# Row-grouped message products, and one-hots that change engines, in a two-layer graph network kernel

## The chip, the cores and the metric

One Trainium2 chip, one of its cores. The metric is device time in microseconds (us) from the start to the end of the program; smaller is better. The engines named below are TensorE (PE, with PEld its weight loads), VectorE (DVE), ScalarE (ACT), GpSimd (POOL) and SyncE (SP), which here only issues transfers.

## The reference, cut to what matters

3125 nodes of 256 features, 50,000 edges sorted by destination, 64 features and one weight for each edge.

```
# layer 1
agg = segment_sum(edge_weight[:, None] * x[src], dst)          # 3125 x 256
x   = layernorm(x + relu(agg @ K + b0))
# layer 2
m_in = concat([x[src], x[dst], edge_attr], axis=1)             # 50000 x (256 + 256 + 64)
m    = relu(m_in @ eW1 + eb1) @ eW2 + eb2                      # eW1 576 x 512, eW2 512 x 256
agg  = segment_sum(m, dst)
h    = relu(concat([x, agg], axis=1) @ nW1 + nb1) @ nW2 + nb2
x    = layernorm(layernorm_gamma_beta(x + h) + x)
```

Everything is float32.

## The kernel before, in words

Edges come in 392 tiles of 128. Because edges are sorted by destination, the destinations of a tile lie in a narrow window of nodes. The program has four stages, one after the other.

**First: neighbour sums of layer 1.** x @ K is computed first and stored (xk). The first 188 tiles are *dense tiles*: for each a product `lw.T @ kr` adds weights into a matrix M. `lw` is a one-hot over 128 columns (the low seven bits of the source); `kr` is a one-hot over 250 to 400 columns (high bits of the source combined with the place of the destination in its window), times the edge weight. DVE makes `kr` in one instruction (`key_rows`, L588), ACT makes `lw` in two: `Square` of (column minus number) into `sq` (`square`, L662) and `Relu(1 - square)` (`low`, L667). The product is L750, DVE adds it to M (L608). The other 204 tiles, in 51 steps of four, make messages (products L771: four products of 32 rows each, on four row groups of the array), and POOL scatters each tile's 128 messages by indirect transfers into three tables in memory (L830). Dense tiles are spread over the first 36 of these steps by a written-out order (`dense_at`). ACT copies the messages out (L686). After the steps M is turned and multiplied by xk (L781, L792).

**Second: the heads.** Seven chunks of nodes are loaded, summed over the tables, and normalized (DVE, POOL, ACT). For each of 25 node blocks PE transposes the block and makes A = x @ eW1[0:256] and B = x @ eW1[256:512], each 128 x 512, in the order of `ab_ops`: A blocks with B blocks between them, then the rest of B (L1406). ACT copies every one out of PSUM (`evacuated`, L1336), SP stores them. DVE clears the sums (L1264, 10.7 us) meanwhile. POOL starts to gather rows of A when all A are stored; SP loads windows of B when all B are stored.

**Third: the loop over 392 tiles.** For each tile, `prod(t)` (L1421, L1430) is one product with 97 rows:

```
rows  0..31  one-hot of the destination in its window   x  32 rows of B
rows 32..95  the edge features                          x  eW1[512:576]
row  96      ones                                       x  eb1
```

128 x 512 in PSUM, in one of six banks. DVE adds the gathered A rows (`join`, L1281), ACT applies relu (L1367), PE adds the tile up by destination (`sums`, L1441: four tiles at once, each on its 32 columns of the array, from the one-hots `hot` of DVE, L1275), ACT copies that out (`evac`, L1373), PE transposes it (`turns`, L1447), DVE adds it into the sums (`add`, L1299). For ACT's one-hot of `prod`: `square` (L1351) and `pick` (L1359), for each window. SP issues for every four tiles one transfer of destinations (`dst_rows`, L1128), one of features (`features`, L1136) and the windows of B (L1173): two in tiles 0 to 255, where two tiles share a window, four in tiles 256 to 391. Each product of fp32 shows in the trace as two passes (two MATMUL records).

The order of PE is written out: at step s it issues `prod(s + 5)`, then `sums` that are due, then `turns`. The tiles of one `sums` call, and when things are due:

```
sums_at.setdefault(sum_tiles[4 * o + 3][r] + 1, []).append((o, r))
evac_at.setdefault(last + 2, []).append(o)
turn_at.setdefault(last + 3, []).append(o)
add_at.setdefault(last + 3 + j, []).append(4 * o + j)
```

So in tiles 0 to 255 an octet is eight tiles, with two `sums` calls (its even and its odd tiles) and one `turns`; in tiles 256 to 391 an octet is four tiles, with one `sums` and one `turns`. DVE's order at step s: `join(s)`, `hots` if s is a multiple of 4, then the `add` that is due at s.

**Fourth: the update** with nW1, nW2 and both norms (L1523, L1537, L1547), bound by PE.

Of the kernel before, what the change touches and what calls it, by code (L numbers as in the profile page):

```python
# [33 lines left out]
P = 128  # L34
W = 64
# [15 lines left out]
def build(nc, a, out, n_nodes, n_tiles):  # L51
# [14 lines left out]
    LEAD = 8  # L66
# [29 lines left out]
    start_at = {w[0]: [b] for b, w in enumerate(sum_tiles)}  # L96
# [9 lines left out]
    CONST_STEPS = 11  # L106
# [19 lines left out]
    with ctx:  # L126
# [63 lines left out]
        nwin = sb(ctx, "nwin", [P, n_tiles])  # L190
# [33 lines left out]
        key = sb(first_layer, "key", [P, ND])  # L224
        nlo = sb(first_layer, "nlo", [P, ND])
# [26 lines left out]
        def message_tables(dve, s_tab, first_pass):  # L252
# [9 lines left out]
            if first_pass:  # L262
                step(dve.tensor_copy(mbase[:, :], first_b[:, :]))
# [3 lines left out]
            dve.tensor_scalar(nwin[:, :], mbase[:, :], pid[:, :], -1.0, ALU.add, ALU.mult)  # L267
# [72 lines left out]
        def neighbour_fast():  # L340
            st = ExitStack()
            with st:
# [42 lines left out]
                sq = sb(st, "sq_d", [P, 4, P])  # L385
# [9 lines left out]
                with nc.Block() as block:  # L395
# [57 lines left out]
                    def _(dve):  # L453
# [63 lines left out]
                        step(dve.scalar_tensor_tensor(nlo[:, :], src_i[:, :], float(P), sci[:, 0:ND], ALU.mult, ALU.subtract))  # L517
# [13 lines left out]
                        for a0, a1, wd in widths:  # L531
                            rel = relS if a1 <= DP else relD
                            ins = dve.scalar_tensor_tensor(key[:, a0:a1], src_h[:, a0:a1], float(wd), rel[:, a0:a1], ALU.mult, ALU.add)
                        step(ins)
                        step(dve.tensor_scalar(key[:, :], key[:, :], far[:, :], None, ALU.add))
# [83 lines left out]
                        for s in range(-4, 4 * NQD + 8):  # L619
# [3 lines left out]
                            for t in dense_at.get(s, []):  # L623
                                key_rows(t)
# [15 lines left out]
                    def _(act):  # L640
# [26 lines left out]
                        def low(t):  # L667

                            act.wait_ge(d_sq, t + 1)
# [27 lines left out]
                        for s in range(-4, 4 * NQD + 8):  # L697
                            k, j = s // 4, s % 4
                            for t in dense_at.get(s, []):
                                if t + 1 < ND:  # L700
                                    square(t + 1)
                                low(t)
# [336 lines left out]
        ab_ops = []  # L1039
        for b in range(NB):  # L1040
            ab_ops.append(("A", b))
            if b % 2 and b >= 3:
                ab_ops.append(("B", (b - 3) // 2))
        ab_ops += [("B", b) for b in range((NB - 3) // 2, NB)]
        assert sorted(ab_ops) == sorted([(z, b) for z in "AB" for b in range(NB)])
# [40 lines left out]
        def message_sum(first_pass):  # L1086
            st = ExitStack()
            with st:
                tag = "a" if first_pass else "b"
                lhs = sb(st, "lhs_m" + tag, [P, 4 * NQ, P])  # L1090
                rhs = sb(st, "rhs_m" + tag, [P, 8, HID])
                drow = sb(st, "drow_m" + tag, [SW, 4 * ND_Q, P], I32)
# [12 lines left out]
                with nc.Block() as block:  # L1105
                    @block.sync
                    def _(sp):
# [10 lines left out]
                        def edge_weights():  # L1118
                            for g in range(8):
                                sp.dma_start(rhs[SW:SW + EA, g, :], a["eW1"][2 * D:2 * D + EA, :]).then_inc(m_wc, 16)  # L1120
                                sp.dma_start(rhs[SW + EA:SW + EA + 1, g, :], a["eb1"]).then_inc(m_wc, 16)

                        def dst_rows(k):
                            t = 4 * k
                            q = t % (4 * ND_Q)
# [599 lines left out]
```

## Time and profile before

| what | value |
|---|---|
| median of 3 runs | 1377.42 us (1374.12 to 1382.03) |
| the profiled execution | 1375.27 us |
| its span, first to last instruction | 1373.4 us |
| PE busy | 1141.2 us (83%), x4757 |
| DVE busy | 779.0 us (57%), x2205 |
| ACT busy | 672.8 us (49%), x1668 |
| POOL busy | 769.5 us (56%), x649 |
| mean granted clock of PE | 0.933 |

Read it so: a busy share is an average over four stages with different limits, so it says little about what a change is worth. Each stage has to be read by itself: which engine has the least idle time in it, and what each engine's idle time waits for. The profiled execution took 1.9 us more than its span.

### The profile page before, as it was taken

Reading aid. Unit: us, or ns where it says so; the run is one execution under the profiler, and the core shown is the slowest. Engines: PE = TensorE matmul, PEld = TensorE weight load, DVE = VectorE, ACT = ScalarE, POOL = GpSimd, SP = SyncE. Lnnn points to the kernel's source line nnn. Section 1 sums busy time; section 2 is a strip of 40 time slices with the busy share of each in tenths; the row PEclk is TensorE's granted clock in tenths of the full one; section 3 lists DMA queues with packets and bytes.
Section 4 is the critical chain, followed back from the end, with each engine's and each line's share of the span. In section 5 each row is a group of like instructions: output and inputs, shape, how many; then the busy total and the mean of one; then the engine's idle time right before and its main releaser. Section 6 shows DMA issues by size and latency. Waiting matters only on the chain. (4 is left out here: it accounts for less than half of the span.)

```text
span 1373.4 us, 21415 instructions
## 1 busy us (share of the span) xinstructions
PE 1141.2 (83%) x4757; PEld 514.8 (37%) x4757; DVE 779.0 (57%) x2205; ACT 672.8 (49%) x1668; POOL 769.5 (56%) x649
## 2 busy tenths in 40 slices
PE   5477777777889348879999999999999899699996
PEld 4344333333666213333222222222233333255654
DVE  8399889988433075305555555555566566233454
ACT  2356445444233124436776677777787787111011
POOL 0188888888888410063676776777666563213222
PEclk9779889889999769999999999999999999899998
DMA  9778777767887488285888888888998885000000
GB/s 343 246 122 139 123 119 127 115 102 122 123 122 112 68 278 281 111 295 150 255 256 254 254 251 266 265 263 260 272 272 261 242 267 173 26 23 24 25 16 32
DMA packets 134057, 242.15 MB, mean 176 GB/s; under 512 B 23492, under 2 KB 72005, under 8 KB 133148
## 3 DMA queue, kind: packets, MB, share of 16 engines
q0 software_dynamic: 62512, 136.01, 43.0%
q1 hardware_dynamic: 70444, 94.28, 22.6%
q10 hardware_dynamic: 960, 10.35, 1.9%
q8 instruction: 43, 0.70, 0.2%
q14 instruction: 98, 0.80, 0.2%
HBM read 184.00 MB, written 56.56 MB: 175 GB/s over the span
## 5 line engine op out<-in xcount | busy, mean ns | idle before, releaser
L1430 PE MATMUL ps_p_ma<-rhs_ma,lhs_ma 97*128 97x512 f32 x784 | 406.5, 629 | 33.9 <-DVE gatA L1281 17.0
L1208 POOL DMA_INDIRECT gatA<-A_scratch,sci x324 | 309.9, 956 | 202.1 <-PE ps_s_ma L1441 84.1
L830 POOL DMA_INDIRECT table_scratch<-msg_q,idx_q x204 | 333.2, 1633 | 83.9 <-issue 57.8
L1367 ACT ACTIVATE gatA<-gatA 128x512 f32<-128x512 f32 x324 | 200.4, 619 | 118.0 <-DVE gatA L1281 117.8
L1281 DVE TENSOR_TENSOR gatA<-ps_p_ma,gatA 128x512 f32<-128x512 f32 x324 | 214.8, 681 | 62.0 <-PE ps_p_ma L1430 61.6
L1430 PEld LDWEIGHTS ps_p_ma<-rhs_ma,lhs_ma 97*128 97x128 f32 x784 | 122.8, 191 | 273.1 <-issue 186.9
L750 PE MATMUL ps_k_d<-kr_d,lw_d 128*128 128x250 f32 (+3 forms) x376 | 147.7, 510 | 69.3 <-DVE M L608 35.6
L1299 DVE TENSOR_TENSOR M<-ps_s_ma,M 128x128 f32 x264 | 75.3, 285 | 133.5 <-PE ps_s_ma L1447 130.6
L1357 ACT ACTIVATE lhs_ma<-drow_ma,nwin 32x128 f32<-32x128 int32 (+1 forms) x264 | 116.1, 440 | 11.8 <-DMA drow_ma<-in_dst_row 11.7
L750 PEld LDWEIGHTS ps_k_d<-kr_d,lw_d 128*128 128x128 f32 x376 | 70.3, 217 | 123.0 <-ACT lw_d L672 68.8
L686 ACT COPY msg_q<-ps_m_q 128x1024 f32<-128x1024 f32 x51 | 51.6, 1012 | 126.0 <-DMA table_scratch<-msg_q,idx_q 70.7
L1441 PE MATMUL ps_s_ma<-gatA,hot_ma 128*32 128x512 f32 x648 | 101.7, 609 | 3.8 <-ACT gatA L1367 3.8
L1566 ACT ACTIVATE uT<-ps_z,nb 128x512 f32<-128x512 f32 (+1 forms) x28 | 18.0, 641 | 164.2 <-PE ps_z L1537 164.2
L1406 PE MATMUL ps_p_ma<-wab,aggd 128*128 128x512 f32 x200 | 93.3, 611 | 0.0
L1363 ACT ACTIVATE lhs_ma<-lhs_ma 32x128 f32<-32x128 f32 (+1 forms) x264 | 90.8, 344 | 0.4
L1275 DVE TENSOR_TENSOR hot_ma<-iota,relS 128x128 f32<-128x128 f32 x98 | 27.8, 285 | 106.2 <-PE ps_s_ma L1441 106.1
L792 PE MATMUL ps_g_d<-xkd,mt_d 128*128 128x256 f32 x300 | 76.1, 393 | 14.1 <-DVE aggd L617 10.0
L593 DVE TENSOR_SCALAR kr_d<-iotaK,key,w_c 128x250 f32<-128x250 f32 (+3 forms) x188 | 85.0, 474 | 3.2 <-PE ps_k_d L750 3.2
L1653 POOL TENSOR_TENSOR rstd<-vare,half 128x4 f32<-128x4 f32 (+1 forms) x14 | 14.5, 1033 | 125.1 <-DVE vare L1600 125.1
L1208 POOL DMA_INDIRECT wab<-A_scratch,sci x68 | 65.0, 956 | 29.3 <-issue 15.5
L665 ACT ACTIVATE sq_d<-iotaK,nlo 128x128 f32<-128x128 f32 x188 | 74.1, 394 | 0.0
L573 DVE SCALAR_TENSOR_TENSOR junk_q<-srow_q,src_c,tri 128x128 f32<-128x128 int32 x204 | 67.6, 343 | 0.0
(154 smaller groups left out, 1458.7 us busy)
## 6 DMA issues: line engine op xcount, KB each, us to landing
rhs_ma<-B_scratch SPq DMA_DIRECT2D x264, 64.0 KB
srow_q<-in_src_row SPq DMA_DIRECT2D x51, 256.0 KB, 4.1
lhs_ma<-in_eaT SPq DMA_DIRECT2D x98, 128.0 KB
table_scratch<-M ACTq DMA_DIRECT2D x3, 3328.0 KB, 16.0
win_q<-xk_scratch SPq DMA_DIRECT2D x204, 32.0 KB
A_scratch<-wts SPq DMA_DIRECT2D x25, 256.0 KB, 2.1
B_scratch<-wts SPq DMA_DIRECT2D x25, 256.0 KB, 4.1
drow_ma<-in_dst_row SPq DMA_DIRECT2D x98, 64.0 KB
```

Of the source, the lines that this page charges most:

```text
L593: dve.tensor_scalar(kr[:, t % 4, 0:n], iotaK[:, 0:n], key[:, t:t + 1], w_c[:, t:t + 1], ALU.is_equal, ALU.mult).then_inc(d_kr, 1)
L750: pe.matmul(ps_k[:, g % 2, 0:n], lw[:, t % 4, :], kr[:, t % 4, 0:n], start=t == dense_tiles[g][0], stop=t == dense_tiles[g][-1]).then_inc( ...
L792: pe.matmul(ps_g[:, 0:D], mt[:, u % 3, z * P:(z + 1) * P], xkd[:, c, :], start=c == 0, stop=c == KT - 1).then_inc(d_gm, 1)
L830: pool.indirect_dma_start(table[table_of[i]][:, :], bass.IndirectOffsetOnAxis(ap=idx[:, i % (4 * IQ):i % (4 * IQ) + 1], axis=0), msg[:, s, ...
L1208: pool.indirect_dma_start(gat(t), None, A_d[:, :], bass.IndirectOffsetOnAxis(ap=sci[:, t:t + 1], axis=0)).then_inc(m_gat[t % NGAT], 16)
L1281: dve.tensor_tensor(gat(t), ps_p[:, t % PB, :], gat(t), ALU.add).then_inc(m_join, 1)
L1357: act.activation(lhs[0:SW, q:q + n, :], drow[:, d:d + n, :], ACT.Square, bias=nwin[0:SW, t:t + 1]).then_inc(m_sq, n)
L1363: act.activation(lhs[0:SW, q:q + n, :], lhs[0:SW, q:q + n, :], ACT.Relu, bias=1.0, scale=-1.0).then_inc(m_pick, n)
L1367: act.activation(gat(t), gat(t), ACT.Relu).then_inc(m_relu, 1)
L1406: mm = pe.matmul(ps_p[:, i % PB, :], aggd[:, b, c * P:(c + 1) * P], (wa if z == "A" else wb)[:, c, :], start=c == 0, stop=c == 1)
L1430: pe.matmul(ps_p[:, t % PB, :], lhs[0:SW + EA + 1, t % (4 * NQ), :], rhs[0:SW + EA + 1, b % 8, :], start=True, stop=True).then_inc(m_prod, 1)
L1441: pe.matmul(ps_s[j * SW:(j + 1) * SW, o % 2, :], hot[:, t % (4 * NQ), :], gat(t), start=r == 0, stop=r == len(sum_tiles[4 * o]) - 1).then_ ...
```

## The change

**In the loop**, four tiles (a quad) are made together, and each tile's product is split into two: `feature`, 64 rows, and `picked`, 32 rows, on rows of the array that do not overlap. The row of ones is gone; its bias is added to B in the second stage. PE issues a quad in this order:

```
feature(0)  rows 0..63        feature(3)  rows 64..127
feature(1)  rows 0..63        picked(0)   rows 64..95     picked(2)  rows 96..127
picked(1)   rows 64..95       feature(2)  rows 0..63      picked(3)  rows 96..127
```

A quad is issued every fourth step, after the `sums` of that step. Banks are handed out by a list (`bank_of`, `bank_after`). ACT's `square` and `pick` work on 64 rows for a quad. SP issues two transfers of destinations and two of features for each quad.

**In the heads**, all A blocks come first, then all B. ACT copies A out; DVE copies B out and adds the bias eb1 in the same instruction, behind its clearing of the sums.

**In the dense tiles**, DVE makes the narrow one-hot times the weight (`low`), ACT makes the wide one in two instructions (`square`, `key_rows`).

```diff
-                        def key_rows(t):
-
-                            n = NB * dense_w[dense_of[t]]
+                        def low(t):
                             if t >= 4:
                                 dve.wait_ge(d_mm, t - 3)
-                            dve.tensor_scalar(kr[:, t % 4, 0:n], iotaK[:, 0:n], key[:, t:t + 1], w_c[:, t:t + 1],
-                                              ALU.is_equal, ALU.mult).then_inc(d_kr, 1)
+                            dve.tensor_scalar(lw[:, t % 4, :], iotaK[:, 0:P], low_c[:, t:t + 1], w_c[:, t:t + 1],
+                                              ALU.is_equal, ALU.mult).then_inc(d_lw, 1)
...
                         def square(t):
-                            if t >= 4:
-                                act.wait_ge(d_lw, t - 3)
-                            act.activation(sq[:, t % 4, :], iotaK[:, 0:P], ACT.Square, bias=nlo[:, t:t + 1]).then_inc(d_sq, 1)
...
+                            n = NB * dense_w[dense_of[t]]
                             if t >= 4:
                                 act.wait_ge(d_mm, t - 3)
-                            act.activation(lw[:, t % 4, :], sq[:, t % 4, :], ACT.Relu, bias=1.0, scale=-1.0).then_inc(d_lw, 1)
+                            act.activation(kr[:, t % 4, 0:n], iotaK[:, 0:n], ACT.Square, bias=nkey[:, t:t + 1]).then_inc(d_sq, 1)
+
+                        def key_rows(t):
+                            n = NB * dense_w[dense_of[t]]
+                            act.wait_ge(d_sq, t + 1)
+                            act.activation(kr[:, t % 4, 0:n], kr[:, t % 4, 0:n], ACT.Relu, bias=1.0, scale=-1.0).then_inc(d_kr, 1)
...
+        bank_of, bank_after, free = [0] * n_tiles, [0] * n_tiles, [(j, -1) for j in range(PB)]
+        for t in range(0, n_tiles, 4):
+            for j, (bank, last) in zip((0, 3, 1, 2), free[:4]):
+                bank_of[t + j], bank_after[t + j] = bank, last + 1
+            free = free[4:] + [(bank_of[t + j], t + j) for j in range(4)]
...
+        ab_ops = [(z, b) for z in "AB" for b in range(NB)]
...
-                            sp.dma_start(lhs[SW:SW + EA, q:q + 4, :], a["eaT"][:, t * P:(t + 4) * P].rearrange("f (j e) -> f j e", e=P)
+                            sp.dma_start(lhs[0:EA, q:q + 3, :], a["eaT"][:, t * P:(t + 3) * P].rearrange("f (j e) -> f j e", e=P)
                                          ).then_inc(m_ea[k % NQ], 16)
+                            sp.dma_start(lhs[EA:2 * EA, q, :], a["eaT"][:, (t + 3) * P:(t + 4) * P]).then_inc(m_ea[k % NQ], 16)
...
+                        if first_pass:
+                            for i in range(NB, 2 * NB):
+                                dve.wait_ge(n_ab, i + 1)
+                                if i == NB:
+                                    dve.wait_ge(n_ev, NB)
+                                    dve.wait_ge(m_wc, 16)
+                                dve.wait_ge(n_st[i % NR], 16 * (i // NR))
+                                dve.tensor_tensor(ring[:, i % NR, :], ps_p[:, i % PB, :], ebias[:, :], ALU.add).then_inc(n_ev, 1)
...
-                        def prod(t):
-                            b = sum_of[t]
-                            if t % 4 == 0:
-                                pe.wait_ge(m_ea[t // 4 % NQ], 16 * (t // 4 // NQ) + 16)
-                            if t == sum_tiles[b][0]:
-                                pe.wait_ge(m_win[b % 8], 16 * (b // 8) + 16)
-                                pe.wait_ge(m_pick, sum_tiles[b][-1] + 1)
-                            if t >= PB:
-                                pe.wait_ge(m_join, t - PB + 1)
-                            pe.matmul(ps_p[:, t % PB, :], lhs[0:SW + EA + 1, t % (4 * NQ), :], rhs[0:SW + EA + 1, b % 8, :],
-                                      start=True, stop=True).then_inc(m_prod, 1)
+                        def quad(k):
+                            t, q = 4 * k, 3 * (k % NQ)
+
+                            def free(j):
+                                if bank_after[t + j]:
+                                    pe.wait_ge(m_join, bank_after[t + j])
+
+                            def feature(j, start):
+                                rows, col = (slice(EA, P), q) if j == 3 else (slice(0, EA), q + j)
+                                return pe.matmul(ps_p[:, bank_of[t + j], :], lhs[rows, col, :], wea[rows, :], start=start, stop=not start)
+
+                            def picked(j, start):
+                                rows = slice((2 + j // 2) * SW, (3 + j // 2) * SW)
+                                u = places(k)[j % 2 % len(places(k))]
+                                return pe.matmul(ps_p[:, bank_of[t + j], :], lhs[rows, q + 1 + j % 2, :], win[rows, u % 8, :],
+                                                 start=start, stop=not start)
+
+                            pe.wait_ge(m_ea[k % NQ], 32 * (k // NQ) + 32)
+                            free(0)
+                            free(3)
+                            feature(0, True)
+                            feature(3, True)
+                            free(1)
+                            free(2)
+                            pe.wait_ge(m_pick, t + 4)
+                            for u in places(k):
+                                pe.wait_ge(m_win[u % 8], 32 * (u // 8) + 32)
+                            feature(1, True)
+                            picked(0, False).then_inc(m_prod, 1)
+                            picked(2, True)
+                            picked(1, False).then_inc(m_prod, 1)
+                            feature(2, False).then_inc(m_prod, 1)
+                            picked(3, False).then_inc(m_prod, 1)
...
-                        for t in range(PB - 1):
-                            prod(t)
+                        quad(0)
                         for s in range(n_tiles + 8):
-                            if s + PB - 1 < n_tiles:
-                                prod(s + PB - 1)
                             for o, r in sums_at.get(s, []):
                                 sums(o, r)
+                            if s % 4 == 0 and s // 4 + 1 < QT:
+                                quad(s // 4 + 1)
```

## Rows read from the trace of the kernel before

**Rows 1.** Stretches of us: length; PE, PEld, DVE, ACT, POOL busy; clock; DMA share; GB/s

```profile
100.00:200.00 100.00, 70.76 (x478) 39.40 (x478) 89.98 (x309) 53.70 (x177) 83.13 (x51) 0.88 0.79 129
...
618.00:970.00 352.00, 340.90 (x1142) 101.54 (x1142) 198.15 (x445) 246.82 (x548) 236.59 (x247) 0.99 0.82 247
970.00:1176.00 206.00, 184.21 (x687) 65.00 (x686) 118.30 (x304) 155.96 (x431) 117.18 (x123) 0.98 0.82 237
1176.00:1373.00 197.00, 176.13 (x541) 99.72 (x540) 75.40 (x232) 18.55 (x29) 49.56 (x35) 0.94 0.07 25
```

**Rows 2.** Groups by line, whole span: busy us, mean ns of one, idle before by releaser

```profile
L830 POOL DMA_INDIRECT table_scratch<-msg_q,idx_q x204 | 333.2, 1633 | 83.9 <-issue 57.8 <-ACT msg_q L686 13.5 <-DMA table_scratch<-msg_q,idx_q 9.2
...
L593 DVE TENSOR_SCALAR kr_d<-iotaK,key,w_c 128x250 f32<-128x250 f32 (+3 forms) x188 | 85.0, 474 | 3.2 <-PE ps_k_d L750 3.2
...
L665 ACT ACTIVATE sq_d<-iotaK,nlo 128x128 f32<-128x128 f32 x188 | 74.1, 394 | 0.0
...
L672 ACT ACTIVATE lw_d<-sq_d 128x128 f32<-128x128 f32 x188 | 56.3, 300 | 12.4 <-PE ps_k_d L750 11.6
...
L686 ACT COPY msg_q<-ps_m_q 128x1024 f32<-128x1024 f32 x51 | 51.6, 1012 | 126.0 <-DMA table_scratch<-msg_q,idx_q 70.7 <-PE ps_m_q L771 54.8
```

**Rows 3.** Timeline, end of second stage and start of the loop, PE: start, length, what

```profile
578.49 0.44 PE L1396 MATMUL ps_s_ma<-ident,M 128*128 128x128 f32 x2 [1.17 <-ACT M L1325]
578.77 29.35 PE L1406 MATMUL ps_p_ma<-wab,aggd 128*128 128x512 f32 x68
617.86 14.26 PE L1430 MATMUL ps_p_ma<-rhs_ma,lhs_ma 97*128 97x512 f32 x26 [9.74 <-DMA rhs_ma<-B_scratch]
```

**Rows 4.** Timeline of PE in the loop, one octet of eight tiles

```profile
724.69 0.66 PE L1447 MATMUL ps_s_ma<-ident,sst_ma 128*128 128x128 f32 x4
...
726.51 3.78 PE L1430 MATMUL ps_p_ma<-rhs_ma,lhs_ma 97*128 97x512 f32 x8 [0.30 <-DVE gatA L1281]
730.22 1.06 PE L1441 MATMUL ps_s_ma<-gatA,hot_ma 128*32 128x512 f32 x8
731.21 1.13 PE L1430 MATMUL ps_p_ma<-rhs_ma,lhs_ma 97*128 97x512 f32 x2
...
735.55 0.66 PE L1447 MATMUL ps_s_ma<-ident,sst_ma 128*128 128x128 f32 x4
```

**Rows 5.** Row-grouped products of the first stage: all of them, then one call

```profile
L771 PE MATMUL ps_m_q<-win_q,pick_q 32*128 32x256 f32 x408 | 42.7, 492 | 14.4 <-issue 11.1 <-ACT pick_q L678 3.3
...
453.50 0.71 PE L771 MATMUL ps_m_q<-win_q,pick_q 32*128 32x256 f32 x8
```

**Rows 6.** Timeline of PE, DVE and ACT, one octet of four tiles

```profile
1127.69 0.60 PE L1447 MATMUL ps_s_ma<-ident,sst_ma 128*128 128x128 f32 x4
1128.13 1.02 PE L1430 MATMUL ps_p_ma<-rhs_ma,lhs_ma 97*128 97x512 f32 x2
1128.50 0.29 DVE L1299 TENSOR_TENSOR M<-ps_s_ma,M 128x128 f32 x1 [2.22 <-PE ps_s_ma L1447]
...
1128.71 0.68 DVE L1281 TENSOR_TENSOR gatA<-ps_p_ma,gatA 128x512 f32<-128x512 f32 x1
1129.31 0.28 DVE L1299 TENSOR_TENSOR M<-ps_s_ma,M 128x128 f32 x1
1129.42 0.63 ACT L1367 ACTIVATE gatA<-gatA 128x512 f32<-128x512 f32 x1 [1.06 <-DVE gatA L1281]
...
1133.38 0.60 PE L1447 MATMUL ps_s_ma<-ident,sst_ma 128*128 128x128 f32 x4
```

**Rows 7.** POOL's gathers, all; then SP's issues and one of SP's waits, 970 to 1160

```profile
L1208 POOL DMA_INDIRECT gatA<-A_scratch,sci x324 | 309.9, 956 | 202.1 <-PE ps_s_ma L1441 84.1 <-issue 75.3 <-DMA A_scratch<-wts 42.8
...
987.40 3.71 SPq L1173 DMA_DIRECT2D rhs_ma<-B_scratch  x4
991.15 0.53 SPq L1136 DMA_DIRECT2D lhs_ma<-in_eaT  x1
...
SPq L1173 <- PE ps_p_ma L1430: 8.1, 19, 1.5
```

More of the change, by code:

```diff
@@ L262, in message_tables @@
             if first_pass:
+                for g in (2, 3):
+                    dve.tensor_scalar(pidn[g * SW:(g + 1) * SW, :], pid[g * SW:(g + 1) * SW, :], -1.0, float(g * SW), ALU.mult, ALU.add)
                 step(dve.tensor_copy(mbase[:, :], first_b[:, :]))
@@ L266, in message_tables @@
             dve.tensor_copy(mbase_i[:, :], mbase[:, :])
-            dve.tensor_scalar(nwin[:, :], mbase[:, :], pid[:, :], -1.0, ALU.add, ALU.mult)
+            for g in (2, 3):
+                rows = slice(g * SW, (g + 1) * SW)
+                dve.tensor_scalar(nwin[rows, :].rearrange("p (k j) -> p k j", j=2),
+                                  mbase[rows, :].rearrange("p (k j) -> p k j", j=4)[:, :, 2 * (g - 2):2 * (g - 2) + 2],
+                                  -1.0, pidn[rows, :], ALU.mult, ALU.add)
             dve.tensor_tensor(relS[:, 0:TA].rearrange("p (g j) -> p g j", j=2), dst_c[:, 0:TA].rearrange("p (g j) -> p g j", j=2),
@@ L1280, in join @@
                             dve.wait_ge(m_gat[t % NGAT], 16 * (t // NGAT) + 16)
[L1281 removed]
+                            dve.tensor_tensor(gat(t), ps_p[:, bank_of[t], :], gat(t), ALU.add).then_inc(m_join, 1)
                         at = {}
@@ L1341, in _ @@
                             norm(1)
-                            for i, (z, b) in enumerate(ab_ops):
-                                if z == "A" and b + 1 < NB:
+                            for b in range(NB):
+                                if b + 1 < NB:
                                     transposed(b + 1)
-                                evacuated(i)
-                                if z == "A" and b + 2 < NB:
+                                if b + 2 < NB:
                                     norm(b + 2)
+                                evacuated(b)
@@ L1365, in relu, with pick @@
+                        def pick(k):
+                            q = 3 * (k % NQ) + 1
+                            act.wait_ge(m_sq, 4 * k + 4)
+                            act.activation(lhs[2 * SW:P, q:q + 2, :], lhs[2 * SW:P, q:q + 2, :], ACT.Relu, bias=1.0,
+                                           scale=-1.0).then_inc(m_pick, 4)
                         def relu(t):
@@ L1373, in evac @@
                             act.copy(sst[:, :], ps_s[:, o % 2, :]).then_inc(m_ev, 1)
-                        for b in range(NS):
-                            if sum_tiles[b][0] < LEAD:
-                                square(b)
-                                pick(b)
+                        for k in range(2):
+                            square(k)
+                            pick(k)
                         for s in range(n_tiles + 8):
                             if s < n_tiles:
-                                for b in start_at.get(s + LEAD, []):
-                                    square(b)
+                                ahead = s % 4 == 0 and s // 4 + 2 < QT
+                                if ahead:
+                                    square(s // 4 + 2)
                                 relu(s)
-                                for b in start_at.get(s + LEAD, []):
-                                    pick(b)
+                                if ahead:
+                                    pick(s // 4 + 2)
                             for o in evac_at.get(s, []):
```

105 lines of the change are left out of this document (50 added, 55 removed).

## The prediction

> **What bounds the kernel now.** I read the stretches first, then the groups by line, then timelines of the stages that the change touches. The stretches [rows 1] show that no one engine bounds the kernel. In the first stage (100 to 200 us) POOL is busy 83 of 100 us. Its scatters took 1.63 us each with 57.8 us of plain issue gaps over 204 of them, so about 1.9 us a scatter; it waited for ACT's messages 13.5 us in all, and no wait for DVE is among its main ones [rows 2]. DVE at 90 us of 100 looks like a bound and isn't one: the scatters bound this stage. In the loop (618 to 1176 us) PE is busy 97% and then 89%. In the last 197 us nothing is touched by the change.
>
> A busy PE in the loop isn't yet a PE bound. The timeline shows a chain that closes over one octet [rows 4, 6]: transposes (T) on PE, 0.81 us later the first `add` on DVE, 0.21 later a `join` of 0.68, a relu of 0.63, the `sums` call (S), products, and T again. One octet takes 10.86 us in tiles 0 to 255 (724.69 to 735.55) and 5.69 us in tiles 256 to 391 (1127.69 to 1133.38). So what counts is what lies on PE between the join and the next T, not only how much PE work there is.
>
> **Products in row groups.** A pass of 512 columns takes 0.43 us (29.35 us for 68) [rows 3]. Does the array run row groups at one time? The nearest rows are the four 32-row products of the first stage: eight passes of 256 columns, 0.22 us each if one followed the other, together 1.7 us, took 0.71 [rows 5]; four at once is what fits. `sums`, on column groups, does eight passes of 512 columns in 1.06 us, not 3.4 [rows 4]. Both have groups of one width. The quad mixes 64 rows with 32, which no row shows. I bound it from both sides. If any groups that don't overlap run together, a quad is three slots of two passes, 3 x 0.86 = 2.58 us, plus 0.11 for the first weight load, which isn't hidden after another kind of product (1.13 against 1.02 us for a single product after S and after T [rows 4, 6]), plus 0.09 to drain at its end: 2.78 us. If groups of unlike width wait for each other, it is: feature 0 with 3, then 1: 1.83; picked 0 with 2, then 1: 1.83 and a drain; feature 2 and picked 3 alone, 0.97 each, with drains; in all 5.9 us. Today four products take four slots, 3.4 us and the waits between.
>
> The trace leans a little to the worse side: when S follows a product or the other way round, the next start comes 1.06 us after a product's, while products in a row come 0.93 apart (3.78 for four, with the last one's tail) [rows 4]. The Trainium skill, TensorEngine Tiling (Array Packing), Key Properties, says that a change of tiling mode, not only of tile, drains TensorE; 64 x 128 and 32 x 128 are two modes there. By it the quad would be the 5.9 us case. The Trainium skill, TensorE: Matmul & The Clock Gate, Part 3, gives each instruction a mask of row strips and lets strips that don't conflict overlap; by it the quad would be 2.78.
>
> Full-height products overlap with every group, so their drains can't tell an exchange of widths from a plain conflict of rows. I take 2.78, the value nearest to the rows that have groups.
>
> **Tiles 0 to 255.** From T's start: `add` 0.81, join of tile 3 of the octet's first quad 1.02 to 1.70. The next quad's first slot needs that join's bank: it starts at 1.85. DVE goes on with 0.60 a join and 0.20 an `add` or `hots` [rows 6]: the join of tile 5 ends at 3.50, and slot two, which needs it, starts at 3.65 and slot three ends, drained, at 5.5. Then both S calls (now neighbours, 1.86 us), at 7.4; then the other quad, 2.78; T at 10.2. Against 10.86 now that is -0.66 an octet, -21 us over 31 octets. So three slots for four bring only a quarter of their 1.7 us, because PE waits for banks. Ends: POOL's gathers take 0.956 + 0.30 each (75.3 us of issue gaps [rows 7]), 10.05 an octet: -25 us. If picked products must let the 64-row product before them drain, 0.1 to 0.2 a quad comes on top: -14. I take -18.
>
> **Tiles 256 to 391.** From T's start the join ends at 1.70, relu ends at 2.36, S starts at 2.45, ends at 3.44, the quad 2.78 more: T at 6.22. Today only some of the next products stand between S and T, because PE issues them one by one; the quad puts all of them there. +0.53 for each of 34 octets: 34 x 6.22 = 211 us. The stretch now takes 206 us and not 34 x 5.69 = 194, as it has stalls of about 12 us; with four quads of windows ahead instead of two, I expect most of these gone: +6. SP is the other end: for four tiles it issues four windows in 3.71 us, then features in 0.53, then destinations [rows 7], and in 190 us it waited only 8.1 us for the windows' release. It is nearly full at 5.7 us, and the change gives it two more transfers, at 0.5 each: 6.5 us a quad, 34 x 6.5 and 4 for the late weight loads = 225: +19. SP is some quads ahead when this part starts, so half of it shows: I take +12. PE idles 2 us of 6.2 there, and its clock may fall at times (it was granted 0.88 in a stretch in which PE was 71% busy [rows 1]): +3, between 0 and +14.
>
> **Heads.** Now PE waits 1.17 us for ACT's norm every second block [rows 3] and still has 17 B blocks left at 578.77. With A first each block is 2 transposes and 4 passes, 1.9 us, and ACT has one copy less for every second of them. At most these 12 waits go, 14 us, as the rest is PE's own work; the node chunks still have to arrive and be summed first, so I take 10, and the heads end near 598 instead of 608.1. DVE's B copies (0.68 like a join) lie under the 1.72, and its 10.7 us clearing is over before. Between heads and loop lie 9.74 us of store and window load [rows 3]; the first quad needs a second window, +1. Sum -9 (-13 to -2).
>
> **Dense tiles.** The wide one-hots have 305 columns on average. On ACT 0.8 ns a column (1012 ns at 1024, 300 at 128 [rows 2]) adds 0.14 us to each of 376 instructions, 53 us over some 270; ACT was busy 54 of 100 [rows 1], so 74. Its messages waited 70.7 us for scatters to land, that is, they are early, and hide this. If they didn't, it would cost up to 10. DVE loses under half of its 85 us, off the path. Scatters may get a little shorter with a freer DVE; they are 1.63 on average. I take -2 (-15 to +10), and +0.5 for four small instructions in the set-up.
>
> **Sum** against the profiled execution: -9 - 18 + 12 + 3 - 2 + 0.5 = -13.5, so 1375.3 - 13.5 = 1361.8. The median of the runs lies 2.1 above the profiled one: 1364.
>
> **Rivals.**
> - *Mixed widths wait for each other* (ends slower). The quad is 5.9 us: per octet of eight 16.5 instead of 10.86, +175; per octet of four 9.4 instead of 5.69, +113 net of the stalls; heads and rest -10. 1655. It decides early: 0.17 us more on each of 98 quads already takes the gain, so from a quad of about 2.95 us. For: the drains above and the page's rule. Against: the groups of one width overlap completely. 0.2.
> - *The gain is eaten by SP and by the join chain.* Tiles 0 to 255 give -14, the rest +19 or more with the clock, heads -5: within 0.5% of 1377. 0.2.
> - *SP or ACT sets a slower pace*: +26 in the last 34 octets, clock +10, ACT late for messages +10, against -14 and -9: about 1395. 0.1.
> - The forecast, 1350 to 1375: 0.5, of which nearly all is below 1370.5. A larger gain than -30 would need POOL's floor and SP's lead at once; it is within the last bit.
>
> 0.5% (7 us) is about what can be told from no change. Faster 0.5, same 0.2, slower 0.3. The range leaves out the first rival: 1340 to 1398.
>
> **What would show it.** In the trace after: `feature` and `picked` passes starting within 0.05 us of each other, quad starts to quad end 2.8 us (or 5.9); T to T 10.2 and 6.2 to 6.5 us; PE idle with DVE's join or ACT's relu as releaser where it had 97%; SP without waits after 970; first loop product near 608; 1.9 us a scatter as before. I'm wrong if the last scatter moves by over 5 us, or if PE's busy share in the loop stays at 97% with the octet shorter than 10.

## The result and the profile after

The changed kernel took **2034.5 us** (median of 4 runs, 2031.2 to 2036.0), the kernel before 1377.2 (median of 4, 1374.1 to 1382.0): ratio 1.477, 95% interval 1.472 to 1.481. It is 48% slower; the forecast was 1364, with a range of 1340 to 1398. The profiled execution of the changed kernel has a span of 2029.4 us, 656 more than before.

Stretches of the changed kernel, with columns as in rows 1: a part of the first stage, then the loop from the first octet's transposes to tile 256, and from there to its last ones.

```profile
100.00:200.00 100.00, 75.29 (x462) 40.44 (x462) 81.32 (x299) 67.84 (x166) 82.49 (x50) 0.83 0.80 126
646.45:1362.16 715.71, 677.75 (x1562) 195.02 (x1561) 188.06 (x420) 211.03 (x391) 230.64 (x242) 0.64 0.42 119
1362.16:1828.57 466.41, 401.44 (x961) 122.52 (x961) 121.01 (x309) 136.69 (x273) 118.12 (x124) 0.63 0.36 103
```

The same two stretches of the kernel before, cut at the same octets:

```profile
637.38:964.60 327.22, 316.54 (x1080) 92.62 (x1081) 185.53 (x420) 232.16 (x513) 230.08 (x241) 1.00 0.85 258
964.60:1172.38 207.78, 187.51 (x689) 66.34 (x689) 121.16 (x309) 159.73 (x443) 121.09 (x128) 0.98 0.83 241
```

The first stretch is 30 octets of eight tiles: 23.86 us each instead of 10.91. The second is 34 octets, nearly all of four: 13.7 instead of 6.1. DVE and POOL do the same work as before in it. PE stays busy, 95% and then 86%, but at a granted clock of 0.64 and 0.63, where it had 1.00 and 0.98. Everything lies in the loop: its two stretches are 647 us longer, the fill ahead of the first transposes takes 42.3 us instead of 19.5, and the first product that waits for a window starts 13.7 earlier; in sum 656.

The groups by line (busy us, mean ns of one) show where PE's time is, with the feature products (64 rows), the picked products (32 rows) and the sums:

```profile
L1454 PE MATMUL ps_p_ma<-wea_ma,lhs_ma 64*128 64x512 f32 x784 | 483.8, 985 | 46.4 <-DVE gatA L1303 31.7 <-DVE wab L1303 7.5 <-DMA win_ma<-B_scratch 6.4
L1459 PE MATMUL ps_p_ma<-win_ma,lhs_ma 32*128 32x512 f32 x784 | 441.0, 876 | 0.0
L1487 PE MATMUL ps_s_ma<-gatA,hot_ma 128*32 128x512 f32 x648 | 176.3, 1060 | 53.4 <-ACT gatA L1391 47.7 <-ACT wab L1391 5.7
...
L831 POOL DMA_INDIRECT table_scratch<-msg_q,idx_q x204 | 329.6, 1616 | 85.6 <-issue 59.3 <-ACT msg_q L687 13.2 <-DMA table_scratch<-msg_q,idx_q 12.2
```

The last row answers to the first of [rows 2]: the first stage is as before.

The timeline of PE over two quads of one octet tells the rest. The first quad is 1005.62 to 1017.17, the second 1020.75 to 1027.66:

```profile
1005.62 3.92 PE L1454 MATMUL ps_p_ma<-wea_ma,lhs_ma 64*128 64x512 f32 x6 [1.25 <-DVE wab L1303]
1009.47 3.78 PE L1459 MATMUL ps_p_ma<-win_ma,lhs_ma 32*128 32x512 f32 x6
1013.17 2.07 PE L1454 MATMUL ps_p_ma<-wea_ma,lhs_ma 64*128 64x512 f32 x2
1015.18 2.07 PE L1459 MATMUL ps_p_ma<-win_ma,lhs_ma 32*128 32x512 f32 x2
...
1020.75 2.97 PE L1454 MATMUL ps_p_ma<-wea_ma,lhs_ma 64*128 64x512 f32 x6
1023.65 1.98 PE L1459 MATMUL ps_p_ma<-win_ma,lhs_ma 32*128 32x512 f32 x6
1025.56 1.12 PE L1454 MATMUL ps_p_ma<-wea_ma,lhs_ma 64*128 64x512 f32 x2
1026.61 1.12 PE L1459 MATMUL ps_p_ma<-win_ma,lhs_ma 32*128 32x512 f32 x2
1027.66 0.66 PE L1493 MATMUL ps_s_ma<-ident,sst_ma 128*128 128x128 f32 x4
```

Products of one width run together: the six passes of 32 rows (three products) that start at 1023.65 take 1.91 us, two slots. Products of unlike width don't: the lone feature product follows at 1025.56 and takes 1.05, then the lone picked one 1.05. The two use rows 0 to 63 and rows 96 to 127, and two banks, and neither takes the other's result, so only the widths are left to keep them apart. That is six slots where the forecast has three. The first quad has the same order at half clock, 11.55 us. The granted clock is the third number from the end in these stretches: the first quad, and the second quad from 1023.65 on with its transposes:

```profile
1005.62:1017.17 11.55, 11.55 (x16) 3.11 (x16) 3.82 (x9) 5.28 (x10) 0.00 (x0) 0.50 0.28 86
...
1023.65:1028.30 4.65, 4.65 (x15) 1.67 (x14) 0.00 (x0) 0.00 (x0) 3.74 (x4) 1.00 0.72 195
```

0.50 is 1.2 GHz, 1.00 is 2.4. The engine isn't idle while it goes at half clock. It had idled for 1.25 us ahead of this first quad; but before the first transposes, from 604.14 to 636.65, it issued nothing but quads, was busy for all of the 32.51 us, and had 0.50 throughout. In both octets looked at (from 636.65 and from 1017.17) the clock is 0.50 through the sums, whose products use all 128 rows, and rises after them, in the next quad's first products.

The heads, last products and first of the loop, answering to [rows 3]:

```profile
589.62 6.17 PE L1430 MATMUL ps_p_ma<-wab,aggd 128*128 128x512 f32 x14
596.57 1.13 PE L1454 MATMUL ps_p_ma<-wea_ma,lhs_ma 64*128 64x512 f32 x4 [0.78 <-DVE wts L1289]
604.14 1.19 PE L1454 MATMUL ps_p_ma<-wea_ma,lhs_ma 64*128 64x512 f32 x1 [6.45 <-DMA win_ma<-B_scratch]
```

The heads end at 595.8 instead of 608.1, and the loop goes on at 604.14 instead of 617.86.

### The profile page after: what moved, and what is told of

It reads as the page before. It is cut to its first block and busy times, and to the rows that moved or that the text cites. A ratio compares the mean times of both kernels' runs of the same rounds, so it can differ in the third digit from the quotient of the medians.

```text
span 2029.4 us, 22421 instructions
## 1 busy us (share of the span) xinstructions
PE 1750.7 (86%) x5541; PEld 684.9 (34%) x5541; DVE 776.6 (38%) x2232; ACT 667.1 (33%) x1345; POOL 767.9 (38%) x649
## 3 DMA queue, kind: packets, MB, share of 16 engines
q1 hardware_dynamic: 82636, 93.75, 15.7%
## 5 line engine op out<-in xcount | busy, mean ns | idle before, releaser
L1454 PE MATMUL ps_p_ma<-wea_ma,lhs_ma 64*128 64x512 f32 x784 | 483.8, 985 | 46.4 <-DVE gatA L1303 31.7
L1459 PE MATMUL ps_p_ma<-win_ma,lhs_ma 32*128 32x512 f32 x784 | 441.0, 876 | 0.0
L1454 PEld LDWEIGHTS ps_p_ma<-wea_ma,lhs_ma 64*128 64x128 f32 x784 | 142.4, 285 | 380.0 <-issue 316.9
L1459 PEld LDWEIGHTS ps_p_ma<-win_ma,lhs_ma 32*128 32x128 f32 x784 | 129.1, 249 | 298.3 <-issue 298.3
L1487 PE MATMUL ps_s_ma<-gatA,hot_ma 128*32 128x512 f32 x648 | 176.3, 1060 | 53.4 <-ACT gatA L1391 47.7
L668 ACT ACTIVATE kr_d<-iotaK,nkey 128x250 f32<-128x250 f32 (+3 forms) x188 | 102.2, 544 | 29.5 <-PE ps_k_d L751 28.4
L1391 ACT ACTIVATE wab<-wab 128x512 f32<-128x512 f32 x68 | 42.1, 628 | 157.6 <-DVE wab L1303 157.0
L673 ACT ACTIVATE kr_d<-kr_d 128x250 f32<-128x250 f32 (+3 forms) x188 | 83.2, 443 | 0.0
L1487 PE MATMUL ps_s_ma<-wab,hot_ma 128*32 128x512 f32 x136 | 68.1, 1060 | 11.4 <-ACT wab L1391 5.7
L1380 ACT ACTIVATE lhs_ma<-drow_ma,nwin 64x256 f32<-64x256 int32 (+1 forms) x132 | 55.5, 444 | 52.5 <-DMA drow_ma<-in_dst_row 50.1
```

The lines of the kernel that those rows point to most:

```text
L668: act.activation(kr[:, t % 4, 0:n], iotaK[:, 0:n], ACT.Square, bias=nkey[:, t:t + 1]).then_inc(d_sq, 1)
L673: act.activation(kr[:, t % 4, 0:n], kr[:, t % 4, 0:n], ACT.Relu, bias=1.0, scale=-1.0).then_inc(d_kr, 1)
L1391: act.activation(gat(t), gat(t), ACT.Relu).then_inc(m_relu, 1)
L1454: return pe.matmul(ps_p[:, bank_of[t + j], :], lhs[rows, col, :], wea[rows, :], start=start, stop=not start)
L1459: return pe.matmul(ps_p[:, bank_of[t + j], :], lhs[rows, q + 1 + j % 2, :], win[rows, u % 8, :], start=start, stop=not start)
L1487: pe.matmul(ps_s[j * SW:(j + 1) * SW, o % 2, :], hot[:, t % (4 * NQ), :], gat(t), start=r == 0, stop=r == len(sum_tiles[4 * o]) - 1).then_ ...
```

## Experiments

The theory after this reading has two parts: unlike widths wait for each other, and besides, PE's clock falls when its products use few of the 128 rows, although it is busy. Its rival is one cause alone, the exchanges of width, whose waits would pull the clock down as idle time might. The order of products in quads was a third suspect.

### 1. Widths sorted

The changed kernel with a quad's products in another order:

```
-  features 0, 3, 1; picked 0, 2, 1; feature 2; picked 3
+  features 0, 3, 1, 2; picked 0, 2, 1, 3
```

> The changed kernel with its quad sorted by width: features 0, 3, 1, 2, then picked 0, 2, 1, 3; everything else the same. Theory 1 (products on groups of unlike width wait for each other and drain): one change of width a quad instead of three, 3 + 2 slots, so about 4.7 us at the full clock where the changed kernel takes 5.9; no picked pass starts before the last feature pass has ended. With the clock as low as in the changed kernel about 1850 us. Rival (only rows in conflict wait, and the changed kernel's cost is the clock alone): picked 2 and 0 start while feature 1 or 2 still runs, three slots, 2.8 us at the full clock.

Measured: 1758.2 us, 276 less than the changed kernel and 92 less than the 1850 expected. Two exchanges of width a quad are gone, and with them one of six slots: features 1 and 2 share rows, so the features take three, the picked products two. PE over a whole quad at full clock, then its transposes:

```profile
969.41 3.15 PE L1454 MATMUL ps_p_ma<-wea_ma,lhs_ma 64*128 64x512 f32 x8
972.49 1.99 PE L1459 MATMUL ps_p_ma<-win_ma,lhs_ma 32*128 32x512 f32 x8
974.41 0.66 PE L1493 MATMUL ps_s_ma<-ident,sst_ma 128*128 128x128 f32 x4
```

The quad takes 5.00 us where the changed kernel's takes 5.92, not the rival's 2.8. The four picked products, in two slots, take 1.92 us. The same work cost 1.91 and 1.05 in the changed kernel, where the fourth came after an exchange. So the exchanges are shown. The two stretches of the loop:

```profile
643.62:1165.55 521.93, 471.68 (x1562) 149.56 (x1560) 188.31 (x420) 211.02 (x391) 229.22 (x241) 0.79 0.57 162
1165.55:1554.22 388.67, 323.68 (x962) 110.59 (x961) 121.15 (x309) 136.55 (x273) 119.50 (x126) 0.68 0.43 126
```

As an estimate, PE's busy time times the clock falls from 434 to 373 us in the first and from 253 to 220 in the second: 94 us, one slot for each of 98 quads. Most of the rest of the 276 is the clock, which the expectation left as it was and which went from 0.64 to 0.79. It is still not 1.00, an octet takes 17.4 us, and the kernel is 28% slower than before.

### 2 and 3. The kernel before with fewer rows

Full order, waits and counts of the kernel before; only the height of each message product is cut, from 97 rows to 32 and to 64 (edge features and bias are left out; at 64 rows half of the features stay in).

```
-  pe.matmul(..., lhs[0:SW + EA + 1, ...], rhs[0:SW + EA + 1, ...])
+  pe.matmul(..., lhs[0:SW, ...], rhs[0:SW, ...])       # second kernel: 0:64
```

> The kernel before with each loop product cut to its first 32 of 97 rows (edge features and bias are left out of the sum): the same number of passes, one after the other, as long as before. Theory A (the clock is lowered when few rows of the array work, however busy the engine is): granted clock in the loop under 0.8 where it was 0.99, time over 1550 us. Rival B (the clock falls because PE idles while it waits for joins): PE waits no more than before, so the clock stays near 0.99 and the time within 1365 to 1395.

> The kernel before with each message product cut from 97 rows to 64 (edge features and bias left out); instructions, order and waits as before. The 32-row form of this ran the whole loop at a granted clock of 0.50 with PE busy 100 of 100 us, 1788 us. Theory A (the clock falls when few rows work): 64 rows lie between; if half of the array is enough, the loop stays at 1.00 and the time at 1377; if not, the clock lies at 0.5 to 0.9 and the time at 1450 to 1788. Rival (the fall came from something else than the number of rows, such as the data): no difference from the kernel before, 1377.

Measured: 1788.0 and 1786.7 us. The loop of the 32-row kernel, then of the 64-row one:

```profile
620.00:1577.00 957.00, 957.00 (x1800) 292.04 (x1800) 312.29 (x733) 403.52 (x971) 353.58 (x370) 0.50 0.48 142
```

```profile
620.00:1577.00 957.00, 957.00 (x1800) 292.21 (x1798) 312.09 (x733) 402.69 (x968) 353.65 (x370) 0.50 0.48 142
```

PE is busy 957 of 957 us and gets 1.2 GHz for all of it; with 97 rows it got 2.4 GHz in the same program. There is no exchange of widths between message products and no idle time here, so the rival falls: the height of the products alone halves the clock. 64 rows are no better than 32. An octet of eight takes 19.31 us and one of four 10.3. No run has a height between 64 and 97 rows, and none changes the values alone and leaves the rows, so whether the rows themselves or what is multiplied on them decides isn't shown.

The Trainium skill, TensorE: Matmul & The Clock Gate, Part 1, says that the gate watches how busy PE is and releases the throttle when it is active. Here page and measurement differ if busy is read as the profile's busy share; the measurement decides.

### 4. Quad order without row groups

The kernel before, products of 97 rows, but issued four at a time after the sums, as the changed kernel does:

```
-  if s + PB - 1 < n_tiles:
-      prod(s + PB - 1)
   sums(...)
+  if s % 4 == 0 and s + 4 < n_tiles:
+      for t in range(s + 4, s + 8):
+          prod(t)
   turns(...)
```

> The kernel before with its 97-row products issued four at a time every fourth step, as the changed kernel issues its quads. Theory (the closed chain from transposes over add, join, relu and sums sets the octet): 11.5 us an octet in tiles 0 to 255 where it was 10.9, 7.1 where it was 5.7 in the last 34, about 1430 us in all. Rival (PE's work alone sets it): no change, 1377. If idling on its own lowers the clock (rival B), the granted clock in the last 34 octets falls under 0.9.

Measured: 1403.2 us, 26 more than before and 27 less than the theory's 1430. The stretches, tiles 0 to 255 and most of the rest:

```profile
631.13:950.49 319.36, 294.00 (x1081) 105.22 (x1080) 185.61 (x420) 232.10 (x513) 228.63 (x241) 1.00 0.86 264
977.37:1200.32 222.95, 162.52 (x613) 66.71 (x612) 108.08 (x277) 139.86 (x388) 102.09 (x108) 0.97 0.66 193
```

The order costs nothing in octets of eight: 10.65 us instead of 10.91, with the clock at 1.00, so the theory's 11.5 was wrong there. It costs 1.35 in each octet of four (7.04 instead of 5.69 where nothing stalls), as the theory had it. A few of these take 8.74, at a clock of 0.80 (1128.70 to 1137.44). The clock of the stretch is 0.97 with PE 73% busy, so rival B's fall under 0.9 didn't come. The transposes and sums of one octet of 7.04 show why it is longer:

```profile
1137.44 0.60 PE L1447 MATMUL ps_s_ma<-ident,sst_ma 128*128 128x128 f32 x4
1139.95 1.06 PE L1441 MATMUL ps_s_ma<-gatA,hot_ma 128*32 128x512 f32 x8 [1.91 <-ACT gatA L1367]
```

All four products are out before the transposes, so PE has nothing to fill the 1.91 us until `add`, join and relu are done, and all products of the next quad follow the sums.

### 5 to 8. The heads, the dense tiles, and both

The kernel before with only one of the two other parts of the change, then with both (twice).

```
heads:  ab_ops = [(z, b) for z in "AB" for b in range(NB)];  B blocks: dve.tensor_copy instead of act.copy
dense:  kr (wide) by act Square(bias=-key), Relu;  lw (narrow) by dve is_equal, mult w
```

> The kernel before with the two other parts of the change: all A blocks before all B blocks with B copied out by DVE (a plain copy, the bias stays in the product), and the wide one-hots of the dense tiles on ACT. By the prediction's terms -9 to -10 and -2: about 1365 us; the trace of the changed kernel has the first loop product 13.7 us earlier, which would give 1363. Rival (the earlier start is given back in the loop, where gathers and joins wait): within 3 us of 1377.

> The kernel before with the new heads only (blocks of A first, B copied by DVE). Theory: the heads carry nearly all of what heads and dense tiles gave together (16 us): 1362 to 1367 us. Rival (half of it came from the dense tiles): 1368 to 1372 us.

> The kernel before with the exchange of one-hots in the dense tiles only. Theory: the scatters bound that stage, DVE is off the path: 1373 to 1377 us. Rival (a freer DVE shortens the scatters or the waits for one-hots): 1366 to 1371 us. Rival (ACT gets too full): 1380 us and more.

| | us, median | ratio to before, 95% interval |
|---|---|---|
| heads alone | 1361.2 | 0.988 (0.981 to 0.994) |
| dense tiles alone | 1373.1 | 1.000 (0.997 to 1.003) |
| both | 1360.3 | 0.988 (0.985 to 0.991) |
| both, again | 1359.7 | 0.990 (0.987 to 0.993) |

The heads carry the gain, 13 us, a little more than the 7 to 12 their theory had (1362 to 1367); the dense exchange gives nothing that can be told. The window load behind the heads also got shorter, as in the changed kernel (with both parts, first run):

```profile
600.34 14.78 PE L1427 MATMUL ps_p_ma<-rhs_ma,lhs_ma 97*128 97x512 f32 x26 [7.10 <-DMA rhs_ma<-B_scratch]
```

7.10 us instead of 9.74. It comes with the heads: 6.90 with the heads alone, 10.23 with the dense tiles alone.

### 9. Groups of one width, three slots

The row groups laid out so that every slot uses all rows and a quad has one change of width. For this the picked products move to four groups of 32, and the windows too.

```
-  free(0); free(2); features 0, 3, 1; picked 0, 2, 1; feature 2; picked 3
+  free(0); free(2); feature(0), feature(2)      # rows 0:64 and 64:128
+  free(1); free(3); feature(1), feature(3)
+  picked(0..3)                                  # rows 32*j : 32*j + 32, all at once
```

> The changed kernel with groups of one width at a time: features 0 with 2 and 1 with 3 on the two 64-row halves, then the four picked products at once on the four 32-row quarters. A quad is three slots with one exchange of width, about 2.9 us at full clock. Theory A (unlike widths wait for each other, and the clock falls when few of the 128 rows work at a time): all rows work in every slot here, the loop's clock is 0.95 or more, an octet of 8 tiles takes 10.0 to 10.6 us, one of 4 tiles 6.0 to 6.6, the kernel 1345 to 1380 us. Rival B (the clock goes by the rows of a single product, however many run at once): the loop's clock stays at 0.65 to 0.75, and the kernel takes 1550 to 1650 us.

Measured: 1651.4 us, outside both theories. PE was busy only 337 of 571 us in tiles 0 to 255, at a clock of 0.79, with waits of up to 9.3 us: the queue that loads its operands was the bound. Waits of this kernel over the whole span:

```profile
PEld ps_p_ma L1445 <- DMA lhs_ma<-in_eaT: 260.4, 55, 9.5
...
PE ps_p_ma L1445 <- DMA lhs_ma<-in_eaT: 231.1, 45, 9.3
```

I had doubled the bytes of the windows (each went to two groups). A quad's transfers on SP, with one issue of two windows:

```profile
805.06 8.59 SPq L1184 DMA_DIRECT2D win_ma<-B_scratch  x2
```

From tile 256 on, where no window is doubled, its clock is 0.94:

```profile
1220.89:1449.85 228.96, 163.46 (x909) 55.30 (x909) 114.82 (x295) 108.15 (x228) 112.71 (x119) 0.94 0.70 205
```

So rival B, whose clock was 0.65 to 0.75 however many products run at once, falls, though its time was nearly met. The same part shows what a quad in three slots costs. One octet of four:

```profile
1256.91 0.66 PE L1480 MATMUL ps_s_ma<-ident,sst_ma 128*128 128x128 f32 x4
1259.48 1.06 PE L1474 MATMUL ps_s_ma<-gatA,hot_ma 128*32 128x512 f32 x8 [1.91 <-ACT gatA L1382]
1260.48 1.99 PE L1445 MATMUL ps_p_ma<-wea_ma,lhs_ma 64*128 64x512 f32 x8
1262.39 1.14 PE L1449 MATMUL ps_p_ma<-win_ma,lhs_ma 32*128 32x512 f32 x8
1263.47 0.66 PE L1480 MATMUL ps_s_ma<-ident,sst_ma 128*128 128x128 f32 x4
```

The quad takes 2.99 us, the octet 6.56. Four 32-row products at once take little over one slot, 1.07 us.

### 10 and 11. The same with a window loaded once

VectorE copies the two windows of a quad to the other half; then the same without the copies after the first eight quads (part of the computation is left out: the second halves are stale).

```
+  dve.tensor_copy(win[2 * SW:P, k % 8, :], win[0:2 * SW, k % 8, :])   # before quad k's picked products
   first kernel: every quad of tiles 0 to 255; second: k < 8 only
```

> The form with groups of equal width again, with what held it back in tiles 0 to 255 taken away: there each quad loaded every window twice (256 KB), SP issued a quad's transfers in 8 to 9 us, and PE waited for features (236 us in all). Now a window is loaded once (128 KB a quad, as in the kernel before) and VectorE copies the two windows of a quad to the other 64 partitions in one instruction. Theory A (with equal widths and all rows at work only the chain of waits is left): octets of 8 tiles 10.0 to 10.9 us at a granted clock of 0.93 or more; octets of 4 tiles 6.55 us as in the last run; the kernel 1355 to 1385 us, so no better than the new heads and dense tiles alone (1360). Rival B (the clock falls below 0.9 once PE is busy over 90%, since each product has few rows): octets of 8 tiles 12 us and more, the kernel 1420 to 1550 us.

> The form with groups of equal width and VectorE's copies left out after the first eight quads (the second copy of each window is stale: part of the computation is left out). In the form with the copies each lay among the joins for which PE's next products wait (0.42 to 0.55 us, two an octet). Theory (the chain of joins, a quad of 3.0 us and a clock near 0.93 are what is left): octets of 8 tiles 10.9 to 11.6 us instead of 12.2 on average, octets of 4 tiles unchanged at 6.55 and more, the kernel 1435 to 1460 us. Rival (the copies cost nothing, the clock alone does it): 12.2 us an octet, 1470 us. Other rival (without the copies the octet comes to the 10.2 us that the prediction worked out): 1410 us.

Measured: 1474.4 us (ratio 1.070, 1.066 to 1.073) with the copies, 1441.6 without. With the copies, theory A's 1355 to 1385 was missed and the time and the octet of rival B were met (12.71 us), but not by its cause alone: the clock was 0.91 in tiles 0 to 255, not below 0.9, and PE was busy 79%. Without them the theory's time was met, its octet nearly (11.88 on average). So the copies do cost: 0.42 us each here, between the joins for which PE's next products wait (DVE, with copies):

```profile
813.84 0.68 DVE L1298 TENSOR_TENSOR gatA<-ps_p_ma,gatA 128x512 f32<-128x512 f32 x1
814.55 0.42 DVE L1324 COPY win_ma<-win_ma 64x512 f32<-64x512 f32 x1
815.00 0.29 DVE L1316 TENSOR_TENSOR M<-ps_s_ma,M 128x128 f32 x1
```

Two neighbouring octets without copies, and PE in the first of them:

```profile
914.16:925.22 11.06, 9.03 (x56) 2.75 (x53) 6.26 (x14) 6.25 (x13) 7.63 (x9) 1.00 0.85 250
925.22:937.86 12.64, 10.61 (x56) 3.16 (x53) 6.26 (x14) 6.25 (x13) 7.63 (x9) 0.86 0.83 247
```

```profile
914.16 0.66 PE L1492 MATMUL ps_s_ma<-ident,sst_ma 128*128 128x128 f32 x4
916.07 1.13 PE L1455 MATMUL ps_p_ma<-wea_ma,lhs_ma 64*128 64x512 f32 x4 [1.25 <-DVE gatA L1298]
917.87 1.13 PE L1455 MATMUL ps_p_ma<-wea_ma,lhs_ma 64*128 64x512 f32 x4 [0.66 <-DVE gatA L1298]
918.92 1.14 PE L1460 MATMUL ps_p_ma<-win_ma,lhs_ma 32*128 32x512 f32 x8
920.00 1.92 PE L1486 MATMUL ps_s_ma<-gatA,hot_ma 128*32 128x512 f32 x16
921.85 2.37 PE L1455 MATMUL ps_p_ma<-wea_ma,lhs_ma 64*128 64x512 f32 x8
924.15 1.14 PE L1460 MATMUL ps_p_ma<-win_ma,lhs_ma 32*128 32x512 f32 x8
```

At full clock the octet takes 11.06 us, with three slots a quad and nothing else added; the kernel before takes 10.86. So three slots a quad, what the forecast took, gain nothing in tiles 0 to 255 in this order. The order isn't quite the forecast's: all picked products come last here, so the joins of a quad start later. The neighbour got a clock of 0.86 and took 1.58 us more. With all rows at work the loop's clock is 0.93, not 0.64 or 0.50. Why it isn't 1.00 stays open, since PE also idles in this form: 18% of tiles 0 to 255, where the quad-order run idled 8% and kept 1.00. From tile 256 on, where both idle about alike (PE 69% busy here, 73% there), the clocks are 0.93 and 0.97.

### 12. The best of it

Heads and dense tiles as changed, 97-row products as before, in quad order for tiles 0 to 255 alone.

```
+  if TA <= s + PB - 1 < n_tiles:
       prod(s + PB - 1)
   sums(...)
+  if s % 4 == 0 and s + 4 < TA:
+      for t in range(s + 4, s + 8): prod(t)
```

> New heads, new dense tiles, full-height products of 97 rows as before, issued four at a time in tiles 0 to 255 alone and one at a time from tile 256 on. In the run with four at a time everywhere an octet of 8 tiles took 10.61 us instead of 10.86, and one of 4 tiles 7.04 instead of 5.69. Theory (the order's loss lies in the octets of 4 tiles alone): 31 octets give 0.24 us each, 7.5 us less than heads and dense tiles alone: 1350 to 1355 us. Rival (the quads' gain is given back at the change of order or to the gathers): 1358 to 1362 us.

> New heads and new dense tiles with the products as before, once more beside the combined form on the same chip. Both theories: 1357 to 1363 us.

Measured: 1354.5 us (6 runs, 1351.0 to 1357.0; ratio 0.986, 0.983 to 0.989) beside 1359.7 for heads and dense tiles alone on the same chip. In the traces 30 octets of eight take 319.45 us instead of 327.03. The intervals of the two ratios overlap, but the runs themselves, six of each on one chip, do so only at their ends (1351.0 to 1357.0 and 1356.7 to 1362.3), and the traces agree with the 5 us between them. It takes 1.4% less than the kernel before and 33% less than the changed one.

## Why the prediction was wrong

**The step that failed first** is the choice between the bounds of the quad, "I take 2.78, the value nearest to the rows that have groups". The right one was the other end, 5.9. The changed kernel's second quad, counted at full clock, has two slots of features (1.91 as the two of picked products beside them), 1.91, 1.05 and 1.05: 5.92 us. The rule of the Trainium skill (TensorEngine Tiling (Array Packing), Key Properties) that a change of tiling mode drains TensorE was the one with the right result; the trace agrees, with 1.05 us for each lone product behind an exchange. The other reading, that whatever lies on separate rows overlaps, held only within one width. The forecast set the rule and the lean in the trace aside for rows that had only one width. Such rows can't decide what two widths do to each other, and an end that costs 290 us of 1377 deserved more than 0.2.

**The step that failed second**, and cost more, is "its clock may fall at times ... +3, between 0 and +14". It tied the clock to idle time, took the term for the last 34 octets only, and gave tiles 0 to 255 none. The 32- and 64-row kernels show half clock at 100% busy. What it cost here, as an estimate from the stretches: PE's busy time at full clock would be 677.75 x 0.64 = 434 us and 401.44 x 0.63 = 253, so 244 + 148 = 392 of the 647 us are clock; the other 255 are slots, exchanges and waits. The first rival's price, 1655, is about right for slots, exchanges and waits (its octets were 16.5 and 9.4; by the same estimate 15.7 and 9.4) and has no term for the clock.

**Tiles 0 to 255, -18**: wrong also in its own case. The chain was worked out well up to the second slot (1.85 and 3.65 us after T; measured 1.91 and 3.71 without copies). The quad was undersized: picked products end 5.84 after T, not 5.5, and the second quad takes 3.37, not 2.78. Of these 0.59, 0.21 is the price of three slots (2.99); in the other 0.38 its second slot waits for a join, a wait the forecast had only in the first quad. T comes at 11.06, not 10.2: +0.2 an octet instead of -0.66.

**Tiles 256 to 391, +12**: the mechanism holds. All products of a quad lie between S and T: 6.56 us an octet at full clock, not 6.22; of the +0.34, 0.2 is the quad. The same shows without row groups (7.04). That the stalls for windows would go was right in the run of experiment 9: from 1221 us on PE waits for no window. Its octets still average 7.0 us, but the longer ones take 8.19, at a clock of 0.79 (1270.02 to 1278.21): that is the clock, for which the forecast had +3. In the two forms of experiments 10 and 11 the average is 7.4 to 7.5; there some waits for features and for ACT's copy of the sums come on top of the clock (0.91 and 0.93).

**SP as a floor** was about right as a number (in the changed kernel a quad's eight transfers take SP 6.3 us, 1515.07 to 1521.38) and irrelevant there, as its octets are 13.7. **POOL's floor** of 10.05 wasn't reached either.

**Heads, -9** (-13 to -2): right in kind. The heads end 12.3 earlier, the loop starts 13.7 earlier, and alone they give 13 us, the far end of the range. The term was small because the window load shrank too, from 9.74 to between 6.5 and 7.1 us, where I had added 1. The cause of that wasn't tried.

**Dense tiles, -2**: right. The last scatter starts at 461.83 instead of 463.68, a scatter takes 1.62 us, and alone the edit gives 1.000. The wide one-hots take ACT 102.2 us for `Square` and 83.2 for `Relu`, 185 in all where it spent 130 before: 55 more, 53 by the forecast, and hidden, as forecast.

**The signs.** Neither sign of being wrong came: the last scatter moved by 1.85 us, and no octet was shorter than 10. What told was the quad, 5.9 us where 2.8 was due, and the clock, for which no sign was set.

## What to carry to other kernels

Row groups pay when what is issued together has one width: sort by width, and count a product that stands alone behind an exchange as a whole slot (1.05 us here). Before cutting a tall product into short ones, ask for the clock as well as for slots: a PE that was 100% busy with products of 64 or 32 rows ran at half speed here. And find what waits for the products: here three slots instead of four, at full clock, left the octet where it was, since PE waited for banks and joins.

## What the runs showed of the hardware that I had not expected

- PE at a granted clock of 0.50 over 957 us in which it was busy throughout, with message products of 32 or of 64 rows; 1.00 with 97 rows in the same program. With 64 and 32 rows in groups that fill the array the clock was 0.91 to 0.94, where PE didn't wait for transfers.
- Four 32-row products of 512 columns on four row groups take 1.07 us together, little over the 0.93 of one.
- SP took between 2.46 and 8.59 us to issue two window loads of 128 KB each in the form with doubled windows. The DMA engines were busy 0.15 of the 2.46 us (818.02 to 820.48) and 0.65 of the 8.59 (805.06 to 813.65): the issuer was held while they weren't full on average.
